# An int8 feed-forward's second pass: the residual add moves to VectorE, part of a conversion to ScalarE

## The chip, the cores and the metric

One core of one Trainium2 chip runs the whole program in one launch. The metric is device microseconds of an execution; the kernel before took 1075.35 us in the median of three runs (1071.76 to 1078.94).

## The reference, cut to what matters

The input x holds 8 sequences of 512 tokens by 256 features. Two rounds of attention and feed-forward are added to it; the change touches only the end of the last of these four layers, an int8-like feed-forward:

```
def _act_fake_quant(x, clip_factor):
    scale = sigmoid(clip_factor) * max(abs(x)) / 127
    return clip(round(x / scale), -128, 127) * scale
xq = _act_fake_quant(x, clip_x)
h  = _act_fake_quant(silu(xq @ Wg.T) * (xq @ Wu.T), clip_down)
x  = x + h @ Wd.T          # 704 hidden features back to 256
```

The scale of h is one number over all 8 sequences, so every product of the first two matrices has to be done before the first h can be rounded. This splits the layer into a first pass (up to h) and a second pass (round h, clamp it, multiply by the down matrix, scale back, add to x, store).

## The kernel before, in words

Each engine has its own program, written out by hand, and semaphores order them. Sequences of 512 tokens are called batches here. x lies in SBUF for the whole kernel as `x_sb` (128 partitions, 32 groups of 256). The hidden features lie in `h_sb` as six blocks for each batch: five of 128 partitions and one of 64, each 512 tokens wide. One batch of the wide part is thus an operand of 128x2560, and of the narrow part one of 64x512 (`PARTS`).

The second pass goes over the 8 batches. For batch n:

- ScalarE (L2003) multiplies h by one over the step and adds the constant 1.5 * 2^23, in place, which rounds it to an integer. It has two instructions for each batch, wide and narrow, and waits for nothing but the scales, so it runs ahead over all batches.
- VectorE, function `integers`: L2079 takes the constant off again, limits at +127 and writes bf16 into `hq` (two slots, by turns); L2084 then limits at -128, in place. Each has a wide and a narrow instruction. Before them stands a wait for the matmuls of batch n-2, which read the same slot.
- TensorE (L2144) does the down product in 24 matmuls of 256 columns, each with its own weights, 12 for each half of 256 tokens. Half 0 writes PSUM bank `ps_o[0]` and half 1 `ps_o[1]`; the trace calls both d_g. Each half waits until VectorE has emptied its bank for the batch before.
- VectorE, function `scale_out` (L2071), multiplies each half by the output step into `scaled`, which lies in the buffer that the trace calls c_sb. In VectorE's order `scale_out` of batch n-1 comes after `integers` of batch n.
- GpSimd (L1951) adds each half of `scaled` to `x_sb`.
- SyncE (L1935) waits for both adds of a batch and stores 512 KB by DMA.

`steps` runs a step function over the batches: two of them written straight, three turns of a loop with two each, then what is left over. `wait` leaves out a wait for a count of zero or less.

Of the kernel before, what the change touches and what calls it, by code (L numbers as in the profile page):

```python
# [12 lines left out]
ACT = mybir.ActivationFunctionType  # L13
# [3 lines left out]
P = 128  # L17
B, S, D = 8, 512, 256
# [9 lines left out]
TB = S // P  # L28
# [15 lines left out]
QMAX = 127.0  # L44
# [42 lines left out]
def wait(eng, sem, value):  # L87

    if isinstance(value, int) and value <= 0:
        return  # L90
    eng.wait_ge(sem, value)


def steps(eng, step, count, per, ahead, behind):

    last = (count - ahead) // per
    for o in range(-ahead, per):
        step(Tile(0, o, per, count))
    with eng.Fori(1, last) as it:
        for o in range(per):  # L100
            step(Tile(it, o, per, count))
    for o in range(count - per * last + behind):
        step(Tile(last, o, per, count))
# [1752 lines left out]
def input_norm(nc, act, m, b):  # L1856

    for n in range(b * TB, (b + 1) * TB):
        nc.scalar.activation(m.c_sb[:, n, :], m.x_sb[:, n, :], ACT.Identity, bias=m.nmr[:, n:n + 1],  # L1859
                             scale=m.rstd[:, n:n + 1]).then_inc(m.y_normed, 1)  # L1860
# [20 lines left out]
def int8_ffn(nc, A, m, out):  # L1881

    with ExitStack() as ctx:  # L1883
        def sb(name, shape, dt=F32):
            return ctx.enter_context(nc.sbuf_tensor(name, shape, dt))

        RING = 3
        h_sb = sb("h_sb", [P, B, IB * S])
# [3 lines left out]
        scaled = flat[:, 0:4 * D].rearrange("p (u k d) -> p u k d", u=2, d=D)  # L1892
# [4 lines left out]
        hq = sb("hq", [P, 2, IB * S], BF16)  # L1897
# [6 lines left out]
        magic = sb("magic", [P, 2])  # L1904
# [10 lines left out]
        turned, stored = m.sem("d_turned"), m.sem("d_stored")  # L1915
        products, silus, hidden, maxed = m.sem("d_products"), m.sem("d_silus"), m.sem("d_hidden"), m.sem("d_maxed")
        h_rounded, h_clamped, h_shifted = m.sem("h_rounded"), m.sem("h_clamped"), m.sem("h_shifted")
        down, outs, added, written = m.sem("d_down"), m.sem("d_outs"), m.sem("d_added"), m.sem("d_written")
        block = ctx.enter_context(nc.Block())
        out_dram = out.rearrange("b (t p) d -> b p t d", p=P)  # L1920
        SIZES = [P] * (IB - 1) + [INNER - (IB - 1) * P]
        PARTS = ((P, 0, IB - 1), (SIZES[-1], IB - 1, IB))
        IN_SCALES, H_SCALES = 5, 9

        def part(ap, rows, lo, hi, t):

            return ap[0:rows, t.n, lo * S:hi * S]

        @block.sync
        def _(sp):  # L1930
            def step(t):
                count = t.times(2, 2)
                count = count if isinstance(count, int) else sp.to_reg(count)
                sp.wait_ge(added, count)
                sp.dma_start(out_dram[t.n], m.x_sb[:, bass.ds(t.times(TB), TB), :]).then_inc(written, 16)  # L1935

            steps(sp, step, B, 2, 0, 0)
            sp.wait_ge(written, 16 * B)

        @block.gpsimd  # L1940
        def _(pool):
            c = Chain(pool, zeroed)
            c.link(nc.gpsimd.memset(magic[:, 0:1], MAGIC))
            c.link(nc.gpsimd.memset(magic[:, 1:2], -MAGIC))
            c.link(nc.gpsimd.memset(h_top[:], 0.0))

            def step(t):
                for half in range(2):
                    wait(pool, outs, t.times(2, half + 1))
                    here = m.x_sb[:, bass.ds(t.times(TB, 2 * half), 2), :]  # L1950
                    nc.gpsimd.tensor_tensor(here, here, scaled[:, half], ALU.add).then_inc(added, 1)  # L1951

            steps(pool, step, B, 2, 0, 0)

        @block.scalar
        def _(act):
            act.wait_ge(m.ln_steps, LN_STEPS * 6)
            act.wait_ge(zeroed, 3)

            for b in range(EARLY, B - 1):  # L1960
                input_norm(nc, act, m, b)

            nc.scalar.activation(magic_silu[:], magic[:, 0:1], ACT.Silu).then_inc(warmed, 1)

            def round_in(t):
                here = y_sb[:, bass.ds(t.times(TB), TB), :]
                nc.scalar.activation(here, here, ACT.Identity, bias=magic[:, 0:1], scale=step_size[:, 0, 1:2]).then_inc(rounded, 1)  # L1967

            def shift_in(t):
                wait(act, clamped, t.times(1, 1))  # L1970
                wait(act, turned, t.times(DC))
                nc.scalar.activation(q[:].rearrange("p t d -> p (t d)"), y_int[:], ACT.Identity, bias=magic[:, 1:2]).then_inc(shifted, 1)

            def store_in(t):
                wait(act, products, t.times(IB, -IB))
                for k in range(DC):
                    wait(act, turned, t.times(DC, k + 1))
                    nc.scalar.activation(qT[:, t.slot, k, :], ps_t[k][:].rearrange("p t d -> p (t d)"), ACT.Copy).then_inc(stored, 1)  # L1978

            def silu_of(t, i):  # L1980
                rows = SIZES[i]
                wait(act, products, t.times(IB, i + 1))
                wait(act, hidden, t.times(IB, i + 1 - RING))
                nc.scalar.activation(silu[0:rows, i % RING, :], ps_g[i % RING][0:rows, :], ACT.Silu, scale=gate_step[0:rows, i:i + 1]).then_inc(silus, 1)  # L1984

            def step(t):
                for i in range(IB):
                    if t.inside():
                        silu_of(t, i)
                    if i == 0 and t.plus(1).inside():  # L1990
                        round_in(t.plus(1))
                    if i == 2 and t.plus(1).inside():
                        shift_in(t.plus(1))
                    if i == 4 and t.plus(1).inside():
                        store_in(t.plus(1))

            act.wait_ge(scales, IN_SCALES)
            steps(act, step, B, 2, 1, 0)

            def down_step(t):  # L2000
                for rows, lo, hi in PARTS:
                    here = part(h_sb, rows, lo, hi, t)
                    nc.scalar.activation(here, here, ACT.Identity, bias=magic[0:rows, 0:1],  # L2003
                                         scale=step_size[0:rows, 1, 1:2]).then_inc(h_rounded, 1)

            act.wait_ge(scales, H_SCALES)
            steps(act, down_step, B, 2, 0, 0)

        @block.vector
        def _(dve):  # L2010
# [57 lines left out]
            def scale_out(t, half):  # L2068
                wait(dve, down, t.times(2, half + 1))
                wait(dve, added, t.times(2, half - 1))  # L2070
                nc.vector.tensor_tensor(scaled[:, half], ps_o[half][:].rearrange("p (k d) -> p k d", d=D),  # L2071
                                        out_step[:].unsqueeze(1).broadcast_to([P, 2, D]), ALU.mult).then_inc(outs, 1)

            def integers(t):

                wait(dve, down, t.times(2, -2))
                for n, (rows, lo, hi) in enumerate(PARTS):
                    wait(dve, h_rounded, t.times(2, n + 1))
                    nc.vector.tensor_scalar(hq[0:rows, t.slot, lo * S:hi * S], part(h_sb, rows, lo, hi, t), -MAGIC, QMAX,  # L2079
                                            ALU.add, ALU.min).then_inc(h_shifted, 1)  # L2080
                for n, (rows, lo, hi) in enumerate(PARTS):
                    here = hq[0:rows, t.slot, lo * S:hi * S]
                    wait(dve, h_shifted, t.times(2, n + 1))
                    nc.vector.tensor_scalar(here, here, -QMAX - 1, None, ALU.max).then_inc(h_clamped, 1)  # L2084

            def down_step(t):
                if t.inside():
                    integers(t)
                if t.plus(-1).inside():
                    for half in range(2):  # L2090
                        scale_out(t.plus(-1), half)

            steps(dve, down_step, B, 2, 0, 1)

        @block.tensor
# [55 lines left out]
def build(nc, A, out, upto=9):  # L2151
    with ExitStack() as ctx:
# [50 lines left out]
        if upto >= 4:  # L2203
            int8_ffn(nc, A, m, out)
        else:
            dump(nc, m, out)
# [44 lines left out]
```

## Time and profile before

| what | value |
|---|---|
| median of three runs | 1075.35 us |
| profiled execution, device time | 1079.3 us |
| span of its trace | 1077.6 us |
| busy share of the span: PE, DVE, ACT, POOL | 79%, 75%, 61%, 38% |
| adds on GpSimd (L1951): first start, last start | 1029.0 us, 1072.7 us |
| matmuls of the down product (L2144) | 192, from 1025.1 us on |
| last DMA issue, time to landing | 1074.3 us, 2.9 us |

The shares are means over four layers with different limits. What the change touches lies in the last 58 us of the span, from about 1019 us on. Times in the trace are counted from the start of the span.

### The profile page before, as it was taken

How to read it: one execution, taken by the hardware profiler on the slowest of the kernel's cores; microseconds unless marked ns; L12 is line 12 of the kernel's file. 1: busy time of each engine (PE TensorE's matmuls, PEld its weight loads, DVE VectorE, ACT ScalarE, POOL GpSimd, SP SyncE). 2: the span in 40 equal slices, each digit the busy share in tenths (PEclk: the TensorE clock that was granted, in tenths of full speed). 3: DMA queues.
4: the chain of work that ended last, by engine and by line, in shares of the span. 5: the costliest groups of instructions: out<-in, count | busy, mean ns of one | idle time of the engine just before them, and what ended most of it. 6: DMA issues, size and time to landing. Idle time of an engine off the chain costs nothing. (4 is left out here: it accounts for less than half of the span.)

```text
span 1077.6 us, 19805 instructions
## 1 busy us (share of the span) xinstructions
PE 853.2 (79%) x6111; PEld 503.1 (47%) x6132; DVE 813.5 (75%) x1512; ACT 657.8 (61%) x1209; POOL 414.8 (38%) x378
## 2 busy tenths in 40 slices
PE   0379999999999985688898779499999997267585
PEld 0235445454455542345555544367666675123242
DVE  5757777778777887378788654748888888869886
ACT  4147777878787664466665255666555557278670
POOL 4455757575666210154445210143333330000056
PEclk9959999999999996699999979589898998589867
DMA  9435343434343300000000020000000000000012
GB/s 319 111 92 128 85 97 78 101 81 95 86 87 90 77 2 1 1 1 1 1 0 1 1 88 6 2 1 1 2 1 0 0 1 1 1 0 1 1 59 97
DMA packets 103493, 48.41 MB, mean 45 GB/s; under 512 B 75384, under 2 KB 98552, under 8 KB 103432
## 3 DMA queue, kind: packets, MB, share of 16 engines
q1 hardware_dynamic: 37384, 43.46, 13.7%
q10 hardware_dynamic: 66048, 4.20, 3.9%
q8 instruction: 31, 0.51, 0.2%
q14 instruction: 30, 0.25, 0.1%
HBM read 34.26 MB, written 12.58 MB: 43 GB/s over the span
## 5 line engine op out<-in xcount | busy, mean ns | idle before, releaser
L571 ACT ACTIVATE probs<-ps_exp,tile_scale 128x512 f32<-128x512 f32 x320 | 210.9, 679 | 86.8 <-PE ps_exp L646 81.6
L386 DVE TENSOR_REDUCE rowmax<-ps_max 128x2 f32<-128x256 f32 (+3 forms) x256 | 201.9, 811 | 29.6 <-PE ps_max L628 28.6
L627 PE MATMUL ps_max<-ks,qs 66*128 66x384 f16 (+3 forms) x512 | 132.9, 315 | 46.8 <-DMA qs<-zeros 26.8
L645 PE MATMUL ps_exp<-qs,ks 66*128 66x384 f16 (+3 forms) x512 | 136.7, 310 | 16.2 <-ACT probs L571 15.7
L1092 POOL TENSOR_TENSOR square<-relu 128x512 f32<-128x512 f32 x64 | 77.3, 1210 | 107.0 <-ACT relu L1060 102.6
L1612 ACT ACTIVATE gate_sb<-c_g,a_t 128x128 f32<-128x128 f32 x256 | 72.8, 368 | 62.3 <-PE c_g L1806 62.0
L628 PE MATMUL ps_max<-mask_qk,ident 128*128 128x128 bf16 x512 | 105.4, 228 | 0.0
L646 PE MATMUL ps_exp<-mask_kq,ident 128*128 128x128 bf16 x512 | 98.6, 224 | 0.0
L645 PEld LDWEIGHTS ps_exp<-qs,ks 66*128 66x128 f16 x512 | 50.9, 99 | 100.1 <-issue 41.4
L659 PE MATMUL ps_out<-probs,vs 128*32 128x512 f32 (+3 forms) x1024 | 92.3, 456 | 2.6 <-issue 1.5
L1796 PE MATMUL c_s<-q_diag,c_xT 128*128 128x512 f32 x128 | 76.3, 680 | 18.3 <-DVE pair L1654 14.2
L627 PEld LDWEIGHTS ps_max<-ks,qs 66*128 66x128 f16 x512 | 51.2, 101 | 81.3 <-issue 31.2
L1120 DVE TENSOR_TENSOR relu<-square,relu 128x512 f16<-128x512 f32 x64 | 58.0, 938 | 35.4 <-ACT relu L1066 35.1
L502 POOL TENSOR_TENSOR att_n<-att,att_rec 128x256 f32<-128x256 f32 x32 | 19.8, 619 | 152.8 <-DVE att_rec L406 152.8
L1555 POOL TENSOR_TENSOR q_diag<-c_xT,own 128x2048 f32<-128x2048 f32 x15 | 55.4, 3697 | 54.3 <-ACT c_xT L1604 39.9
L1060 ACT ACTIVATE relu<-b_h,fc_scale 128x512 f32<-128x512 f32 x64 | 43.8, 684 | 52.8 <-remote 27.5
L1654 DVE TENSOR_TENSOR pair<-c_s,gate_sb 128x512 f32<-128x512 f32 x64 | 43.8, 684 | 39.0 <-ACT gate_sb L1612 22.3
L1817 PE MATMUL c_in<-vals,pair 128*128 128x33 f32 x512 | 67.7, 278 | 5.5 <-DVE total L1688 4.6
L1192 PE MATMUL b_o<-pj_w,relu 128*128 128x256 bf16 x512 | 63.9, 282 | 9.9 <-DVE relu L1120 9.8
L1951 POOL TENSOR_TENSOR x_sb<-x_sb,c_sb 128x512 f32 (+1 forms) x16 | 31.4, 1978 | 103.6 <-DVE c_sb L2071 103.6
L1817 PEld LDWEIGHTS c_in<-vals,pair 128*128 128x128 f32 x512 | 66.0, 202 | 7.8 <-DVE pair L1654 5.1
L1192 PEld LDWEIGHTS b_o<-pj_w,relu 128*128 128x128 f16 x512 | 50.9, 101 | 25.1 <-DVE relu L1120 9.0
(350 smaller groups left out, 1976.0 us busy)
## 6 DMA issues: line engine op xcount, KB each, us to landing
scratch<-parts SPq DMA_DIRECT2D x128, 64.0 KB, 2.5
qs<-scratch SPq DMA_DIRECT2D x64, 128.0 KB
ks<-scratch SPq DMA_DIRECT2D x64, 128.0 KB
c_sb<-in_ctx SPq DMA_DIRECT2D x8, 512.0 KB, 8.8
x_sb<-in_x SPq DMA_DIRECT2D x8, 512.0 KB, 8.8
vs<-in_ctx ACTq DMA_DIRECT2D x32, 128.0 KB, 3.3
out<-x_sb SPq DMA_DIRECT2D x8, 512.0 KB, 2.9
qs<-maxparts SPq DMA_DIRECT2D x64, 4.0 KB, 1.7
```

Of the source, the lines that this page charges most:

```text
L386: nc.vector.tensor_reduce(rowmax[:, t.slot2, :].rearrange("p (g i) -> p g i", i=QB)[:, 2 * h:2 * h + 2, i], ps_max[n % 2][:, :, 0:P * (i + ...
L571: nc.scalar.activation(probs[:, prob_slot(t, e), :], ps_exp[e % 2][:], ACT.Exp, scale=tile_scale[:, t.slot:t.slot + 1]).then_inc(exp_done, 1)
L627: nc.tensor.matmul(o, qs[:, t.slot, g, P * i:P * (i + 1)], ks[:, t.slot, g, 0:P * (i + 1)], start=True, stop=False)
L628: last = nc.tensor.matmul(o[:, P * i:P * (i + 1)], ident16[:], mask_qk[:], start=False, stop=True)
L645: nc.tensor.matmul(o, ks[:, t.slot, g, P * j:P * (j + 1)], qs[:, t.slot, g, P * j:POS], start=True, stop=False)
L646: last = nc.tensor.matmul(o[:, 0:P], ident16[:], mask_kq[:], start=False, stop=True)
L659: last = nc.tensor.matmul(ps_out[2 * AD * g:2 * AD * (g + 1), P * j:POS], vs[:, t.slot, g * QB + j, :], probs[:, prob_slot(t, e), col:col ...
L1092: nc.gpsimd.tensor_tensor(sq[:, n % 4, :], r[:, n % 4, :], r[:, n % 4, :], ALU.mult).then_inc(squares, 1)
L1192: last = nc.tensor.matmul(ps_o[half][:, i % 2, :], r2[:, t.slot, k, n, i * P:(i + 1) * P], m.pj_w[:, n, :], start=(k == 0 and n == 0), sto ...
L1612: last = nc.scalar.activation(gate_sb[:, u % 2, g, :], ps_g[u % 2][:, g, :], ACT.Exp, bias=m.a_t[:, j, bass.ds(t.row(HH * k + g), 1)])
L1796: nc.tensor.matmul(ps_s[u % 2][:], xT[:, t.slot, DC + k, cols], q_diag[:, t.slot, k, :, cols], start=True, stop=True).then_inc(scored, 1)
L1817: last = nc.tensor.matmul(ps_in[:, h * W:(h + 1) * W], pair[:, u % 4, g, :], vals[:, t.slot, j, h, :], start=True, stop=True)
```

## The change

GpSimd's loop of adds goes away; GpSimd keeps its three fills at the start of the layer. VectorE gets a function `add_out`, which adds each half of `scaled` to `x_sb` behind both `scale_out`s of the batch. ScalarE gets a third instruction for each batch: it takes the constant off blocks 0 and 1 (128x1024) and writes them as bf16 into `hq`, behind a wait for the matmuls of batch n-2 and for its own wide rounding. VectorE's wide conversion is left with blocks 2 to 4 (128x1536). As ScalarE does not limit, the second VectorE instruction now limits on both sides, over all blocks, behind a wait for ScalarE's blocks. ScalarE's loop is written out straight over the 8 batches.

```diff
+        act_shifted = m.sem("h_act_shifted")
...
+        ACT_SHIFTS = 2
...
-            def step(t):
-                for half in range(2):
-                    wait(pool, outs, t.times(2, half + 1))
-                    here = m.x_sb[:, bass.ds(t.times(TB, 2 * half), 2), :]
-                    nc.gpsimd.tensor_tensor(here, here, scaled[:, half], ALU.add).then_inc(added, 1)
-
-            steps(pool, step, B, 2, 0, 0)
...
+                wait(act, down, t.times(2, -2))
+                wait(act, h_rounded, t.times(2, 1))
+                nc.scalar.activation(hq[:, t.slot, 0:ACT_SHIFTS * S], part(h_sb, P, 0, ACT_SHIFTS, t), ACT.Identity,
+                                     bias=magic[:, 1:2]).then_inc(act_shifted, 1)
+
             act.wait_ge(scales, H_SCALES)
-            steps(act, down_step, B, 2, 0, 0)
+            for b in range(B):
+                down_step(Tile(0, b, 2, B))
...
+            def add_out(t, half):
+
+                wait(dve, outs, t.times(2, half + 1))
+                here = m.x_sb[:, bass.ds(t.times(TB, 2 * half), 2), :]
+                nc.vector.tensor_tensor(here, here, scaled[:, half], ALU.add).then_inc(added, 1)
+
             def integers(t):
 
                 wait(dve, down, t.times(2, -2))
                 for n, (rows, lo, hi) in enumerate(PARTS):
+                    lo = max(lo, ACT_SHIFTS)
                     wait(dve, h_rounded, t.times(2, n + 1))
...
                 for n, (rows, lo, hi) in enumerate(PARTS):
                     here = hq[0:rows, t.slot, lo * S:hi * S]
+                    if n == 0:
+                        wait(dve, act_shifted, t.times(1, 1))
                     wait(dve, h_shifted, t.times(2, n + 1))
-                    nc.vector.tensor_scalar(here, here, -QMAX - 1, None, ALU.max).then_inc(h_clamped, 1)
+                    nc.vector.tensor_scalar(here, here, QMAX, -QMAX - 1, ALU.min, ALU.max).then_inc(h_clamped, 1)
...
                     for half in range(2):
                         scale_out(t.plus(-1), half)
+                    for half in range(2):
+                        add_out(t.plus(-1), half)
```

## Rows read from the trace of the kernel before

**Rows 1.** The chain that ended last, its end: start us, length us, engine, tile, line.

```profile
1060.27 2.81 DVE hq L2079 x2
...
1063.74 1.25 DVE hq L2084
1065.01 0.69 DVE c_sb L2071
1065.74 6.11 PE d_g L2144 x24
1071.87 0.70 DVE c_sb L2071
1072.75 1.25 POOL x_sb L1951
```

**Rows 2.** VectorE in order of time, 1017 us to the end: start, length, line, operation.

```profile
1022.21 1.82 DVE L2079 TENSOR_SCALAR hq<-h_sb 128x2560 bf16<-128x2560 f32 x2 [2.66 <-ACT h_sb L2003]
1023.95 1.01 DVE L2084 TENSOR_SCALAR hq<-hq 128x2560 bf16<-128x2560 bf16 x2
...
1040.30 1.01 DVE L2084 TENSOR_SCALAR hq<-hq 128x2560 bf16<-128x2560 bf16 x2
1041.24 1.27 DVE L2071 TENSOR_TENSOR c_sb<-d_g,out_step 128x512 f32<-128x512 f32 x2
1042.43 2.88 DVE L2079 TENSOR_SCALAR hq<-h_sb 128x2560 bf16 x2
1045.24 2.08 DVE L2084 TENSOR_SCALAR hq<-hq 128x2560 bf16<-128x2560 bf16 x2
...
1065.01 1.27 DVE L2071 TENSOR_TENSOR c_sb<-d_g,out_step 128x512 f32<-128x512 f32 x2
```

**Rows 3.** VectorE's conversions by shape, 1017 us to the end: busy us, mean ns | idle.

```profile
L2079 DVE TENSOR_SCALAR hq<-h_sb 64x512 bf16 x6 | 8.9, 1483 | 0.0
L2079 DVE TENSOR_SCALAR hq<-h_sb 128x2560 bf16<-128x2560 f32 x2 | 3.0, 1494 | 2.9 <-ACT h_sb L2003 2.9
L2079 DVE TENSOR_SCALAR hq<-h_sb 64x512 bf16<-64x512 f32 x2 | 0.8, 412 | 0.0
```

**Rows 4.** GpSimd, ScalarE, TensorE and SyncE's queue in order of time.

```profile
1019.58 25.05 ACT L2003 ACTIVATE h_sb<-h_sb,magic,step_size 128x2560 f32<-128x2560 f32 x16 [5.34 <-DVE out_step L2064]
1025.11 11.03 PE L2144 MATMUL d_g<-down_w,hq 128*128 128x256 bf16 x48 [6.67 <-DVE hq L2084]
1031.99 2.45 POOL L1951 TENSOR_TENSOR x_sb<-x_sb,c_sb 128x512 f32<-128x512 f32 x1 [1.67 <-DVE c_sb L2071]
1034.46 40.19 SPq L1935 DMA_DIRECT2D out<-x_sb  x8
1041.97 9.67 PE L2144 MATMUL d_g<-down_w,hq 128*128 128x256 bf16 x48 [2.13 <-DVE c_sb L2071]
```

**Rows 5.** Three other lines, each alone: instructions, duration ns min/median/max, starts us, forms.

```profile
L1129 DVE TENSOR_TENSOR x_sb<-x_sb,scaled x16: 691/693/1148, 484.4 to 616.6; 128x512 f32<-128x512 f32 x8, 128x512 f32 x8
L1972 ACT ACTIVATE q<-y_int,magic x8: 1148/1148/1149, 946.8 to 1003.0; 128x1024 bf16<-128x1024 f32 x8
L2032 DVE TENSOR_SCALAR y_int<-c_sb x8: 676/684/694, 946.1 to 1002.3; 128x1024 f32<-128x1024 f32 x4, 128x1024 f32 x4
```

**Rows 6.** Stretches: length, busy us (instructions) of PE, PEld, DVE, ACT, POOL; PE clock, DMA.

```profile
954.00:1012.00 58.00, 46.22 (x228) 17.65 (x230) 58.00 (x94) 48.26 (x72) 0.00 (x0) 1.00 0.00 1
1034.00:1035.00 1.00, 1.00 (x6) 0.53 (x6) 1.00 (x2) 1.00 (x2) 0.44 (x1) 0.69 0.00 0
1036.30:1039.90 3.60, 3.52 (x24) 2.00 (x24) 3.60 (x3) 3.60 (x3) 3.57 (x2) 1.00 0.18 61
1039.90:1041.90 2.00, 0.00 (x0) 0.00 (x0) 2.00 (x5) 2.00 (x3) 0.19 (x1) 0.89 0.40 142
1041.90:1045.00 3.10, 3.03 (x13) 1.39 (x14) 3.10 (x4) 2.73 (x2) 2.88 (x2) 0.50 0.22 78
1058.60:1059.70 1.10, 0.08 (x1) 0.00 (x0) 1.10 (x3) 0.00 (x0) 0.33 (x1) 1.00 0.00 0
```

## The prediction

> **What bounds the kernel now.** I read the chain of waits from its end first. In the second pass it goes through VectorE's two conversions and its scaling, batch after batch, and enters TensorE's matmuls only for the last batch; behind those come one scaling and GpSimd's last add [rows 1]. So VectorE sets the beat. VectorE in order of time confirms it: the runs of it shown from 1040.30 us on tell no idle, and from the scaling that starts at 1041.24 us to the one at 1065.01 us four batches take 23.77 us, 5.94 each [rows 2]. TensorE needs 3.52 us for a batch at full clock and 6.1 at 1.2 GHz [rows 1, 6]. ScalarE rounds 8 batches in 25.05 us, 3.13 each, and is through long before the end [rows 4].
>
> The second view to read is how long the same instruction takes. In batches 0 and 1, with no add of GpSimd under way, the narrow conversion takes 0.41 us; in the six later ones 1.48 [rows 3]. GpSimd's add of batch 0's second half, at 1031.99 to 1034.44 us [rows 4], lies over the first of them. No output DMA had been issued by then (the first at 1034.46, rows 4), and ScalarE was busy in batches 0 and 1 as well, so I take the adds as what holds VectorE up. Undisturbed, the two conversions take 1.74 us from start to start (1022.21 to 1023.95), the two clamps 0.94 and the two scalings 1.19 (1040.30, 1041.24, 1042.43) [rows 2]: 3.87 for a batch. The other 2.07 of the 5.94 is the disturbance.
>
> **The change part by part.** Durations come from the profiled execution, 1079.3 us with a span of 1077.6; that run lies 3.95 above the median of 1075.35, so I take off the gain from the median.
>
> *GpSimd's adds leave.* VectorE's 2.07 us per batch goes. Bounds: nothing, if something else stretches it (a rival below), and all of it.
>
> *The adds on VectorE.* The same operation on the same shapes, x plus a scaled buffer, has a row: 0.693 us median, 1.148 at most [rows 5]. Instructions back to back overlap a little (two scalings of 0.67 or so start 0.60 apart, rows 1 and 2), so two adds cost 1.23; with the worst duration 2.3. I take 1.23, as GpSimd, which worked beside that line, is silent here. Their waits are for scalings that lie one or more instructions back on VectorE itself: nothing.
>
> *A smaller wide conversion.* 0.412 for 512 and 1.494 for 2560 elements [rows 3] give 0.53 ns per element; 1024 fewer save 0.54.
>
> *ScalarE's blocks.* 128x1024 from f32 to bf16 with the same function and bias has its row, 1.148 us [rows 5]. With 3.13 of rounding a batch takes 4.2 of ScalarE, under VectorE's new beat below. The new wait for the matmuls of batch n-2 now stands ahead of the next rounding, so I follow it. Blocks 0 and 1 of batch 0 are through at about 1023.9, where the first clamp starts today (1023.95); those of batch 1 at 1028.1, so its clamps end a us or so later than now, while TensorE is busy with batch 0 until 1031.1. From then on ScalarE is some 2 us ahead of the clamp that waits. Behind that clamp stand the scalings, and TensorE for them. Cost: nothing while that lead holds; without it, what is missing comes on every beat.
>
> *The two-sided clamp.* No row shows a second limit on bf16. On f32, min and max over 1024 elements took 0.684 [rows 5], the rate of the conversions. Ends: no change, and the rate of the adds, one 0.693 for each 512 elements, so 3.47 and 0.69 for a pair that now takes 0.94. I take no change, since L2079 also does two operations at the fast rate.
>
> *Straight loop on ScalarE, no loop on GpSimd, SP's queue.* ScalarE's issue is hidden by its lead; SP waits for the same count and issues the same 8 DMAs. Nothing.
>
> **The sum.** VectorE's beat: 3.87 - 0.54 + 1.23 = 4.56. Batches 0 to 2 on TensorE are bound as now by the low clock: batch 1 ends at 1036.14 [rows 4]. Then VectorE does a scaling (0.60), two adds (1.23), conversions (1.20), clamps (0.94), a scaling (0.67), with 0.3 for the hand-overs: batch 3 starts at 1041.1, where it started at 1041.97 [rows 4]. Four beats later batch 7 starts at 1059.3, not 1065.74 [rows 1]: 6.4 gained.
>
> The last batch ran 6.1 us at 1.2 GHz [rows 1]. The granted clock rose to full at 1034.4 after TensorE had been busy since 1025.11, and fell back when it had idled 2.0 us between batches [rows 4, 6]. With the new beat it idles 4.56 - 3.52 = 1.04. An idle of that size, 1058.6 to 1059.7, left it at full clock, and the first pass ran 58 us at full clock with TensorE 80% busy (46.22 of 58) [rows 6]; here it would be 77%. So I take 3.52 for the last batch: 2.6 more. At the end a scaling and two adds (1.9) replace a scaling, a hand-over and an add (1071.87 to 1074.0, 2.1): 0.2. Together 9.2 us: 1075.35 - 9.2 = **1066.2**.
>
> Two rows speak of VectorE's overlap: scalings that last 0.67 to 0.69 start 0.60 apart [rows 1, 2]. The Trainium skill, "VectorE: DVE Perf Modes", section "The DRAIN you can't avoid", says that the next operation does not start until the pipe is empty, though one that is not held starts earlier. By the first half of that the durations would add up; the trace disagrees with it at every pair.
>
> **The rivals.**
>
> 1. *TensorE's clock keeps falling in the gaps.* For it: it fell behind the gap at 1040 us, and the last batch ran low too [rows 1, 6]. Against: that gap was 2 us, the new ones are half of it. Then batches 3, 5 and 7 take 6.1 and the others a beat of 4.56: starts 1041.1, 1047.2, 1051.8, 1057.9, 1062.5; 1068.6 and 2.0 to the last add, not 1074.0: 3.4 gained, **1072.0**.
>
> 2. *VectorE's instructions don't overlap.* Durations end to end make: 0.95 + 0.41 for the conversions, 1.1 for the clamps (1.01 with their overlap), 1.34 and 1.39 for scalings and adds, 5.2 a beat; batch 3 starts 0.5 later and batch 7 at 1062.4: 6 gained, **1069.3**. The pairs above speak against it. It is what the first half of the skill's rule on the drain would make of this kernel.
>
> 3. *Slower: the two-sided clamp loses the fast rate.* Place: L2084, on the beat. It decides once the pair takes over 0.94 + 1.38 = 2.3 us, for then the beat passes 5.94. At the far end of 4.16 the beat is 7.8, batch 3 starts at 1044.3, batch 7 at 1075.5, TensorE is at the low clock after such gaps, and the last add ends at 1083.7: 9.7 lost, **1085**. Against: the rows of min and max, and of two operations in L2079.
>
> 4. *It doesn't do what it says: the long conversions are not GpSimd's doing.* Then the beat is 5.94 - 0.54 + 1.23 = 6.63: 3.9 lost, **1079**. Against: the add that lies over the first long one.
>
> 5. *TensorE stays at 1.2 GHz all through*, as in the first two batches: 1025.1 and 8 times 6.05, 2.1 for the end: 1.5 lost, **1077**. Against: it rose after 9.3 busy us, and those are the same.
>
> **How the numbers follow.** Chances: forecast 0.60, rivals in their order 0.25, 0.03, 0.04, 0.04, 0.04. Runs of one kernel spread by 3.6 to each side, so the forecast's own range is 1062.6 to 1069.8. With most of rival 1 and half that spread above it the range is 1062.5 to 1074.5, which leaves out some 2 in 10. One per cent is 10.75 us, about what a measurement of this kernel tells from no change. Faster by more than that needs 1064.6: a quarter or so of the forecast's cases, 0.16. Slower by more needs all of rival 3, 0.02. Within: 0.82.
>
> **What would show it.** In the trace after: the narrow conversion at 0.41 in all 8 batches, the wide at 0.95, adds of 0.69, a clamp pair of 1.01; the scalings of the last batches 4.56 apart; a clock of 1.00 from 1034 us to the end, with a last batch of 3.52; no idle of VectorE that ScalarE's blocks end after batch 1. Adds above 1 us, a clamp above 2, or VectorE waiting for ScalarE in every batch would make the forecast wrong.

## The result and the profile after

The changed kernel takes 1064.31 us in the median of 19 runs (1060.35 to 1073.26), the kernel before, on the same chips, 1074.01 (1069.44 to 1081.91). The ratio is 0.9911, 95% interval 0.9892 to 0.9929: 9.6 us of 1074. That is faster, clear of no change, but by less than one per cent, where the prediction had put most of its chances. The forecast was 9.2 us and 1066.2.

Single executions of one kernel differ by some 10 us. As far as the traces tell, that lies ahead of the second pass: the output step starts between 1009.9 and 1023.2 us in the traces below, while two traces of the changed kernel agree within 0.5 us on the pass. So I measure the pass inside one trace, from the start of the output step (VectorE, `out_step`) to the end of the span: 58.41 us before (1019.19 to 1077.6), 48.35 after (1015.95 to 1064.3), 10.06 less.

VectorE after, in order of time (start, length, line, operation, idle before it), which answers [rows 2]:

```profile
1020.63 1.02 DVE L2093 TENSOR_SCALAR hq<-hq 128x2560 bf16<-128x2560 bf16 x2 [0.39 <-ACT hq L2002]
...
1024.79 1.02 DVE L2093 TENSOR_SCALAR hq<-hq 128x2560 bf16<-128x2560 bf16 x2 [0.46 <-ACT hq L2002]
...
1036.40 1.27 DVE L2071 TENSOR_TENSOR c_sb<-d_g,out_step 128x512 f32<-128x512 f32 x2
1037.60 1.28 DVE L2078 TENSOR_TENSOR x_sb<-x_sb,c_sb 128x512 f32 x2
1038.80 1.28 DVE L2086 TENSOR_SCALAR hq<-h_sb 128x1536 bf16 x2
1040.01 1.01 DVE L2093 TENSOR_SCALAR hq<-hq 128x2560 bf16<-128x2560 bf16 x2
1040.94 1.27 DVE L2071 TENSOR_TENSOR c_sb<-d_g,out_step 128x512 f32<-128x512 f32 x2
```

One beat is 1040.94 - 1036.40 = 4.54 us: 1.20 for two scalings, 1.20 for two adds, 1.21 for two conversions, 0.93 for two clamps. ScalarE's blocks hold up the clamp in batches 0 and 1 alone. The same groups of instructions by shape (busy us, mean ns of one | idle), to be held against [rows 3, 5]:

```profile
L2078 DVE TENSOR_TENSOR x_sb<-x_sb,c_sb 128x512 f32 x12 | 7.7, 675 | 0.0
L2093 DVE TENSOR_SCALAR hq<-hq 128x2560 bf16<-128x2560 bf16 x8 | 6.5, 815 | 0.8 <-ACT hq L2002 0.8
L2086 DVE TENSOR_SCALAR hq<-h_sb 128x1536 bf16 x6 | 5.7, 947 | 0.0
L2086 DVE TENSOR_SCALAR hq<-h_sb 64x512 bf16 x6 | 2.5, 411 | 0.0
```

The narrow conversion is back at 0.41 us in the loop, where it took 1.48 beside GpSimd's adds [rows 3]. TensorE after, in order of time (idle before it in brackets):

```profile
1021.80 9.61 PE L2155 MATMUL d_g<-down_w,hq 128*128 128x256 bf16 x48 [6.61 <-DVE hq L2093]
1032.59 3.52 PE L2155 MATMUL d_g<-down_w,hq 128*128 128x256 bf16 x24 [1.18 <-DVE c_sb L2071]
1037.14 3.52 PE L2155 MATMUL d_g<-down_w,hq 128*128 128x256 bf16 x24 [1.02 <-DVE c_sb L2071]
...
1055.30 3.52 PE L2155 MATMUL d_g<-down_w,hq 128*128 128x256 bf16 x24 [1.02 <-DVE c_sb L2071]
```

Every batch from 2 on takes 3.52 us with 1.02 to 1.18 idle before it. The clock in three stretches (length, busy us of PE, PEld, DVE, ACT, POOL, then PE clock):

```profile
1025.00:1028.00 3.00, 3.00 (x14) 1.37 (x13) 1.50 (x4) 2.96 (x3) 0.00 (x0) 0.50 0.02 5
1028.00:1029.00 1.00, 1.00 (x9) 0.62 (x8) 1.00 (x2) 1.00 (x2) 0.00 (x0) 0.99 0.00 0
1037.10:1058.90 21.80, 17.62 (x120) 9.99 (x120) 20.67 (x37) 13.07 (x10) 0.00 (x0) 1.00 0.32 107
```

It rose from half (1.2 GHz) to full (2.4 GHz) at about 1028.0, 6.2 us after TensorE began, and stayed up to the last matmul. The pass by stretches, one trace each; the kernels of the experiments stand beside it:

| kernel | output step to batch 2 | batch 2 to batch 7 | batch 7 to the last scaling | to the end | pass |
|---|---|---|---|---|---|
| before | 17.12 | 29.43 | 6.13 | 5.73 | 58.41 |
| changed | 16.64 | 22.71 | 3.56 | 5.44 | 48.35 |
| adds on VectorE alone | 17.24 | 25.55 | 5.03 | 5.44 | 53.26 |
| ScalarE's blocks alone | 16.51 | 26.89 | 3.56 | 5.75 | 52.71 |
| changed, GpSimd busy beside | 17.49 | 29.41 | 6.13 | 6.36 | 59.39 |
| changed, three blocks | 16.72 | 22.16 | 3.56 | 5.51 | 47.95 |
| changed, warmed | 15.06 | 22.71 | 3.56 | 5.45 | 46.78 |
| before, filled | 17.11 | 29.70 | 3.56 | 5.70 | 56.07 |
| adds on VectorE alone, filled | 17.25 | 25.37 | 3.57 | 5.44 | 51.63 |
| the best version | 14.68 | 21.90 | 3.56 | 4.04 | 44.18 |

(Starts of TensorE's batches 2 and 7 and of the last scaling, taken from the timelines; "before" 1036.31, 1065.74 and 1071.87.) The 10.06 us are 0.48 ahead of batch 2, 6.72 on five beats, 2.57 in the last batch and 0.29 at the end.

### The profile page after: what moved, and what is told of

Its sections match the earlier page's. It is cut to its first block and busy times, and to the rows that moved or that the text cites. A ratio compares the mean times of both kernels' runs of the same rounds, so it can differ in the third digit from the quotient of the medians.

```text
span 1064.3 us, 19816 instructions
## 1 busy us (share of the span) xinstructions
PE 845.2 (79%) x6132; PEld 499.4 (47%) x6132; DVE 807.7 (76%) x1528; ACT 666.6 (63%) x1217; POOL 383.2 (36%) x362
## 5 line engine op out<-in xcount | busy, mean ns | idle before, releaser
L628 PEld LDWEIGHTS ps_max<-mask_qk,ident 128*128 128x128 bf16 x512 | 51.8, 101 | 0.0
```

Of the source, the lines that this page charges most:

```text
L628: last = nc.tensor.matmul(o[:, P * i:P * (i + 1)], ident16[:], mask_qk[:], start=False, stop=True)
```

## The experiments

The theory: GpSimd's adds stretched VectorE, VectorE set the beat, and a shorter beat leaves TensorE gaps so short that it keeps the full clock. Rivals: ScalarE's share carries the gain; the residual's hand-over and not GpSimd's work was the cost; the clock changes nothing.

**Adds on VectorE alone.** Against the kernel before, GpSimd's loop goes and VectorE's `add_out` comes:

```diff
-            steps(pool, step, B, 2, 0, 0)
...
+                    for half in range(2):
+                        add_out(t.plus(-1), half)
```

> The adds on VectorE alone: GpSimd does nothing in the pass, ScalarE converts nothing, the clamps stay one-sided. Theory (GpSimd's adds cost VectorE 2.07 us a batch, the adds themselves 1.20, the smaller conversion gives 0.54): beat 4.54 + 0.54 = 5.08 us, narrow conversion 0.41, TensorE idle 1.56 us between batches. Batch 7 starts some 4.5 us earlier than before; 4.7 us gained (1069.3) if the clock falls in such gaps as rival 1 had it, 7 us (1067) if it holds. Rival (ScalarE's share carries the gain): 0 to 2 us gained, 1072 to 1074.

Measured: ratio 0.9962 (0.9938 to 0.9985), pass 53.26, 5.15 less than before. The beat is 5.11 (scalings at 1026.45 and 1052.00, five beats). TensorE:

```profile
1027.18 3.53 PE L2144 MATMUL d_g<-down_w,hq 128*128 128x256 bf16 x24 [0.26 <-DVE c_sb L2063]
1032.26 8.60 PE L2144 MATMUL d_g<-down_w,hq 128*128 128x256 bf16 x48 [1.55 <-DVE c_sb L2063]
1042.49 8.60 PE L2144 MATMUL d_g<-down_w,hq 128*128 128x256 bf16 x48 [1.64 <-DVE c_sb L2063]
1052.73 4.99 PE L2144 MATMUL d_g<-down_w,hq 128*128 128x256 bf16 x24 [1.64 <-DVE c_sb L2063]
```

Two batches together take 8.60 and not 7.0, and the last 4.99 and not 3.52: behind each of the gaps of 1.55 to 1.64 us the clock fell, as in the stretch behind the first of them:

```profile
1030.71:1032.26 1.55, 0.00 (x1) 0.01 (x1) 1.55 (x4) 1.55 (x3) 0.00 (x0) 1.00 0.48 159
1032.26:1036.00 3.74, 3.74 (x17) 1.85 (x17) 3.74 (x6) 3.11 (x2) 0.00 (x0) 0.54 0.19 67
```

So the case with a falling clock (4.7 us) came, and the beat is as the theory had it; the ratio's interval is 1.6 to 6.7 us.

**ScalarE's blocks and the two-sided clamp alone.** Against the changed kernel, GpSimd's adds are back and VectorE's are gone:

```diff
+            steps(pool, step, B, 2, 0, 0)
...
-                    for half in range(2):
-                        add_out(t.plus(-1), half)
```

> ScalarE's blocks and the two-sided clamp alone; GpSimd goes on adding. Theory: the narrow conversion stays at 1.48 us, the beat goes from 5.94 to about 5.4, 5 beats give 2.7 us: 1071; TensorE's idle is 1.9 us and the last batch is at the low clock as before. Rival (ScalarE's share carries the gain): beat 4.6, 1065. Second rival (GpSimd's adds fill whatever VectorE leaves, so a shorter conversion only moves the blocking): beat 5.9, 1074.

Measured: ratio 0.9954 (0.9929 to 0.998), pass 52.71, 5.70 less than before. VectorE's conversions by shape, and TensorE's last batch:

```profile
L2088 DVE TENSOR_SCALAR hq<-h_sb 64x512 bf16 x6 | 8.9, 1487 | 0.0
L2088 DVE TENSOR_SCALAR hq<-h_sb 128x1536 bf16 x6 | 6.5, 1081 | 0.0
```
```profile
1055.89 3.52 PE L2155 MATMUL d_g<-down_w,hq 128*128 128x256 bf16 x24 [0.84 <-DVE c_sb L2079]
```

The narrow conversion stays at 1.49 and the five beats give 2.54, as expected. The miss is the last batch, which found the full clock: another 2.57. Batch 5 began at the low clock; batch 6 followed it at once at full clock, so the gap ahead of the last batch was 0.84. On which batch the low clock falls is a matter of this one trace; the interval of the ratio (2.1 to 7.6 us) takes in the gain with and without the last batch.

**GpSimd busy beside the changed kernel.** Against the changed kernel:

```diff
+            def step(t):
+                for half in range(2):
+                    wait(pool, outs, t.times(2, half + 1))
+                    wait(pool, beside, t.times(2, half - 1))
+                    nc.gpsimd.tensor_tensor(spare[:, half], spare[:, half], spare[:, half], ALU.add).then_inc(beside, 1)
+
+            steps(pool, step, B, 2, 0, 0)
```

> The changed kernel, and besides it GpSimd adds a spare buffer to itself (same shapes, released by the same scalings, nothing waits for it). Theory (it is GpSimd's reading and writing at the same time that stretches VectorE, not that the residual is handed over): narrow conversion 1.48 us, VectorE's own adds up to 1.15, beat 6.6 to 7.2, TensorE idle over 2 us and low clock by turns; batch 7 starts 10 to 13 us later than in the changed kernel: 1075 to 1080. Rival (the hand-over or something else than GpSimd's work): beat stays 4.54, 1064.

Measured: ratio 1.0029 (0.9996 to 1.0061): the whole gain is gone. The pass is 59.39, 11.0 longer than the changed kernel's. VectorE's adds and narrow conversions, and GpSimd's adds, by shape:

```profile
L1955 POOL TENSOR_TENSOR c_sb<-c_sb 128x512 f32<-128x512 f32 x16 | 19.8, 1254 | 115.6 <-DVE c_sb L2081 115.6
L2088 DVE TENSOR_TENSOR x_sb<-x_sb,c_sb 128x512 f32 x12 | 15.5, 1330 | 0.0
...
L2096 DVE TENSOR_SCALAR hq<-h_sb 64x512 bf16 x6 | 2.5, 409 | 0.0
```

No other engine waits for GpSimd here and nothing is handed over, and the beat is back at 5.88 (29.41 for five; 29.43 in the kernel before). So it is GpSimd's work itself that VectorE pays for. The expectation missed where: the conversions stayed at 0.41, and VectorE's adds went from 0.68 to 1.33, as GpSimd, released by the scalings, was through before the conversions came. Two operations of 0.65 more make 1.3 a beat, not 2 to 2.7.

**Three blocks on ScalarE.**

```diff
-        ACT_SHIFTS = 2
+        ACT_SHIFTS = 3
```

> ScalarE converts three of six blocks. Theory: VectorE's own work falls to 4.27 us a batch, but ScalarE's cycle rises from 4.16 to 4.16 + 0.43 = 4.6 us and takes over the beat; VectorE waits for ScalarE's blocks in every batch, some 0.3 us; 1064 to 1065, no change. Rival (VectorE stays the bound as ScalarE runs ahead): beat 4.27, 1.4 us gained, 1063.

Measured: ratio 0.9901 (0.9871 to 0.9931), pass 47.95, 0.4 less than the changed kernel's. A late beat on VectorE:

```profile
1052.35 1.02 DVE L2093 TENSOR_SCALAR hq<-hq 128x2560 bf16<-128x2560 bf16 x2 [0.23 <-ACT hq L2002]
```

The first beats are 4.27, then ScalarE's lead is used up and VectorE waits 0.23 for it (beat 4.59, scalings at 1048.71 and 1053.30). With two blocks VectorE sets the beat, with three ScalarE does.

**Warmed.** The changed kernel, in which TensorE does 28 matmuls that nobody reads while it waits for the first clamps.

```diff
             spread_top(1)
+            for i in range(28):
+                nc.tensor.matmul(ps_u[i % RING][:, 0:D], qT[:, 0, 0, 0:P], m.down_w[:, i % (IB - 1), :], start=True, stop=True)
             pe.wait_ge(scales, H_SCALES)
```

> The changed kernel with 28 matmuls more ahead of the pass, whose product nobody reads, in the time in which TensorE waits for the first clamps. Theory (batches 0 and 1 are bound by the low clock): TensorE starts batch 0 at full clock, batch 2 starts some 1.6 us earlier against the start of the pass, bound by VectorE's batch then; the beat stays 4.54. 1.6 us gained on the changed kernel: 1062.7. Rival (the start is bound by ScalarE and VectorE anyway, or the extra matmuls hold up the first batch): 1064 to 1065.

Measured: ratio 0.9889 (0.9848 to 0.993), which alone does not tell it from the changed kernel; the pass is 46.78, 1.57 less, all of it ahead of batch 2 (15.06 for 16.64). TensorE:

```profile
1018.86 4.56 PE L2146 MATMUL d_u<-down_w,qT 128*128 128x256 bf16 x28
1025.67 3.51 PE L2157 MATMUL d_g<-down_w,hq 128*128 128x256 bf16 x24 [2.25 <-DVE hq L2093]
1030.43 3.51 PE L2157 MATMUL d_g<-down_w,hq 128*128 128x256 bf16 x24 [1.24 <-DVE c_sb L2071]
```

**The kernel before, filled.** 12 such matmuls behind each of batches 2 to 7, nothing else.

```diff
                     last.then_inc(down, 1)
+                if not isinstance(t.it, int):
+                    for i in range(12):
+                        nc.tensor.matmul(ps_u[i % RING][:, 0:D], qT[:, 0, 0, 0:P], m.down_w[:, i % (IB - 1), :], start=True, stop=True)
```

> The kernel before with 12 matmuls more behind each of batches 2 to 7, whose product nobody reads, in TensorE's idle time; all else as before. It puts a price on the clock alone. Theory: VectorE's beat stays 5.9 us, the clock holds from batch 2 on, the last batch takes 3.52 and not 6.09: 2.6 us gained, 1070 to 1071. Rival (the low clock is hidden, or the extra matmuls are in the way): 1073 or above.

Measured: ratio 0.9967 (0.994 to 0.9994), pass 56.07, 2.34 less. The last batch at full clock, 3.52 for 6.09:

```profile
1061.14 3.52 PE L2144 MATMUL d_g<-down_w,hq 128*128 128x256 bf16 x24 [1.06 <-DVE c_sb L2071]
```

That is the price of the clock alone in the kernel before. It lies in the last batch (2.57); the five beats gain nothing from the full clock (29.70 for 29.43), as VectorE covers TensorE there.

**Adds on VectorE alone, filled.** The first experiment with 8 such matmuls behind each batch.

> The adds on VectorE alone, as in the first experiment (beat 5.08, TensorE idle 1.55 us, clock falling by turns), with 8 matmuls more behind each of batches 2 to 7 in TensorE's idle time. Theory (what that experiment lacks to 7 us is the clock, which falls in its gaps): beat 5.08, last batch 3.52, 6.5 to 7 us gained on the kernel before: 1066 to 1067. Rival (it lacks the shorter conversion for another reason): 1069 as without them.

Measured: ratio 0.9926 (0.9904 to 0.9949), pass 51.63, 6.78 less than before and 1.63 less than without them:

```profile
1060.72 3.52 PE L2144 MATMUL d_g<-down_w,hq 128*128 128x256 bf16 x24 [0.57 <-DVE c_sb L2063]
...
1065.79 3.52 PE L2144 MATMUL d_g<-down_w,hq 128*128 128x256 bf16 x24 [0.57 <-DVE c_sb L2063]
```

Of the 1.63, 1.46 lie in the last batch and 0.18 on the beats. So what the adds alone lack to 6.8 is the clock.

**What the runs point to, first try.** The changed kernel, warmed, and with these changes; for the last batch SyncE also stores by halves:

```diff
-        ACT_SHIFTS = 2
+        ACT_SHIFTS = (2, 3)
...
-            act.wait_ge(scales, H_SCALES)
+            act.wait_ge(scales, H_SCALES - 1)
...
+                    else:
+                        for half in range(2):
+                            scale_out(t.plus(-1), half)
+                            add_out(t.plus(-1), half)
```

> The changed kernel with what the runs point to: the 28 matmuls ahead of the pass; ScalarE converts two and three blocks by turns, which evens its cycle (4.16 and 4.58) with VectorE's beat (4.54 and 4.27); ScalarE starts when the step is known and does not wait for the output step (0.38 us); the last batch is added and stored by halves, the first of them under the matmuls of the second. Theory: 1.6 + 0.7 + 0.4 + 0.9 us: 3.5 gained on the changed kernel, 1060.5 to 1061. Rival (these hide behind each other, the first batches above all): 1062 to 1064.

Measured: ratio 0.9898 (0.986 to 0.9936), no better than the changed kernel by the runs; pass 45.22, 3.13 less. TensorE, and two stretches:

```profile
1023.74 3.51 PE L2166 MATMUL d_g<-down_w,hq 128*128 128x256 bf16 x24 [1.87 <-DVE hq L2097]
1028.93 8.40 PE L2166 MATMUL d_g<-down_w,hq 128*128 128x256 bf16 x48 [1.67 <-DVE c_sb L2075]
```
```profile
1027.30:1028.90 1.60, 0.00 (x0) 0.01 (x1) 1.60 (x4) 1.60 (x1) 0.00 (x0) 1.00 0.00 0
1028.90:1032.00 3.10, 3.07 (x17) 1.60 (x17) 3.10 (x6) 3.10 (x4) 0.00 (x0) 0.72 0.16 55
```

Three blocks in batch 1 made its clamp wait 1.05 us for ScalarE (0.46 with two), the gap ahead of batch 1 grew from the warmed kernel's 1.24 to 1.67, and the clock fell.

**The same with two blocks in batches 0 and 1, beside the changed kernel again.** (The "seventh experiment" below is the version just above.)

> The changed kernel again, beside the next one on the same chip. All theories: 0.990 to 0.992 of the kernel before, the beat 4.54 us, full clock from batch 2 on, the pass (from the output step to the end) 48.3 us long.

> The version of the seventh experiment, but with two blocks on ScalarE in batches 0 and 1 and then two and three by turns, so that TensorE's gap behind batch 0 is 1.2 us and not 1.7. Theory (the clock fell in that longer gap): full clock in all 8 batches, batch 2 starts 1.2 us earlier than there, the pass is 44 us long, 4.3 less than the changed kernel's: about 1060, 0.987 of the kernel before. Rival (the clock falls there whatever the gap): 45.2 us as before, 1061.

Measured, on one chip: the changed kernel again 1067.33 us, ratio 0.9917 (0.9882 to 0.9952), pass 48.83; the new version 1058.79, ratio **0.9845** (0.9802 to 0.9888), pass 44.18. It beats both kernels: the kernel before by its interval, the changed one by 4.2 to 4.7 us in the pass. Its median is 8.5 us lower than the changed kernel's on that chip, more than the pass accounts for. All eight batches ran at full clock, each in 3.51 to 3.53 us; the first three:

```profile
1023.69 3.51 PE L2168 MATMUL d_g<-down_w,hq 128*128 128x256 bf16 x24 [1.85 <-DVE hq L2099]
1028.45 3.51 PE L2168 MATMUL d_g<-down_w,hq 128*128 128x256 bf16 x24 [1.25 <-DVE c_sb L2077]
1032.90 3.52 PE L2168 MATMUL d_g<-down_w,hq 128*128 128x256 bf16 x24 [0.94 <-DVE c_sb L2077]
```

## Why the prediction held, and where a step missed

The number came out closer than the method can tell: single executions of the kernel before spread over 12 us, and 0.7 us of the pass's gain came from a step that missed (the fifth point below).

- **VectorE sets the beat; GpSimd's adds stretch it.** Held, and shown by the busy GpSimd, which took the gain away with no wait on it. Rival 4 is out. One reading was wrong: in the kernel before the chain enters TensorE's matmuls for batch 3 too, not only for the last. The first row below is of that chain; the second shows VectorE's wait behind that batch, which ran at the low clock. It cost VectorE 0.17 us, once:

```profile
1041.97 6.10 PE d_g L2144 x24
1048.09 0.69 DVE L2071 TENSOR_TENSOR c_sb<-d_g,out_step 128x512 f32<-128x512 f32 x1 [0.17 <-PE d_g L2144]
```

- **The terms.** Add 0.675 for 0.693, two of them 1.20 for 1.23; narrow 0.411 and wide 0.947 for 0.41 and 0.95; two-sided clamp 0.815 where the one-sided took 0.81, so rival 3 is out. Beat 4.54 for 4.56.
- **Overlap.** Adds that last 0.68 start 0.60 apart, like the scalings. Rival 2, by which the beat were 5.2, is out. The Trainium skill, "VectorE: DVE Perf Modes", "The DRAIN you can't avoid", has both cases; the pairs that follow each other at once in this pass start like the one that is not held.
- **The clock holds.** Held: 3.52 for the last batch, 1.02 us idle. Rival 1's mechanism is real and near: with the adds alone the gap is 1.55 and the clock falls. So the blocks on ScalarE, costed at 0.54 a beat, are worth more than that. They take the gap to 1.02. With them 4.91 us of the pass are gained on the adds alone: 2.84 on the beats, 1.47 in the last batch, 0.60 ahead of batch 2, where the clock's rise differs from trace to trace. The forecast had the two effects but not that this part buys the clock. Alone the two parts gained 5.15 and 5.70 us of the pass, 10.85 in sum; together they gained 10.06, mainly because the last batch's clock is gained only once.
- **Batches 0 to 2 as now: the step that missed.** The clock rose 6.2 us after TensorE began, not 9.3, and batch 3 started 21.2 us after the output step, where the forecast had 21.9. That is 0.7 of the 0.9 us that the pass gained more than forecast. (In [rows 6] the clock of 0.69 puts the rise of the kernel before at 1034.6, not 1034.4: half a clock up to there and full behind it gives that mean. So it is 9.5 us.) The change does not ensure the earlier rise: in the changed kernel's second trace the clock rose after 9.6 us, the three batches 0 to 2 ran 14.53 us in one piece and the pass was 0.48 longer, against what was expected of it. Without extra matmuls ahead, it rose after 5.8 to 6.2 us in the other four traces with ScalarE's blocks and after 9.5 to 9.6 in the four without them; whether the change makes the early rise likelier stays open. Rival 5 is out, as the clock rose in every trace.
- **ScalarE's lead.** Held: waits of 0.39 and 0.46 in batches 0 and 1, none after. Its own new wait costs 0.2 to 0.3 us in batches 5 to 7 and nobody waits for that:

```profile
1045.24 1.15 ACT L2002 ACTIVATE hq<-h_sb,magic 128x1024 bf16<-128x1024 f32 x1 [0.27 <-PE d_g L2155]
```

- **The end.** 0.29 for 0.2.

## What to carry to other kernels

Price an idle engine's help by what it does to the busy one: GpSimd's adds ran off VectorE's queue and still cost it 2.07 us a batch, where doing them itself cost 1.20. Look for the same instruction at two durations and for what runs beside the longer ones. When VectorE feeds TensorE, a cut of half a microsecond on the beat can decide whether the clock falls in the gaps, so measure a change in two parts whole, and not as the sum of its parts; matmuls that nobody reads put a price on the clock and can keep it up.

## What the runs showed of the hardware

GpSimd's adds lengthened different VectorE instructions as they fell: conversions from SBUF (0.41 to 1.49), clamps (the narrow one, 0.28 to 1.34), and adds with two inputs in SBUF (0.68 to 1.33), but not the scalings, which read PSUM: 0.678 without GpSimd in the changed kernel and 0.677 beside its spare adds. The Trainium skill, "SBUF — State Buffer", "Who interferes with whom", says that an instruction with two inputs in SBUF contends with a GpSimd instruction that reads SBUF, while one with a single input there and outside the two-port modes does not; the traces agree on both. The conversions and clamps have a single input in SBUF and were held up; which mode they run in no view here shows.

When the long instructions ended tells that they waited for an add of GpSimd and then ran at their usual pace, rather than ran slowly. In the kernel before all six long narrow conversions ended 0.28 us behind the end of an add, and the three long narrow clamps 0.15 behind one. Beside the spare adds VectorE's adds ended 0.55 behind. That is each time what the instruction takes alone (0.41, 0.28, 0.68) less 0.13. GpSimd's adds got longer too: 1.26 us alone, 2.2 to 2.9 where a wide conversion or clamp of VectorE ran beside them. One of the clamps, which ends at 1059.07, and the two adds ahead of its end, which end at 1058.92:

```profile
1053.85 5.07 POOL L1951 TENSOR_TENSOR x_sb<-x_sb,c_sb 128x512 f32 x2 [2.01 <-DVE c_sb L2071]
1057.73 1.34 DVE L2084 TENSOR_SCALAR hq<-hq 64x512 bf16<-64x512 bf16 x1
```

So what an add of GpSimd cost VectorE here hung on where it fell, and not only on how long it was.

The granted clock, once at full, held over gaps of up to 1.26 us and fell behind every gap of 1.55 to 2.48 once batches had been running; yet it held over gaps of 2.25, 1.87 and 1.85 right behind the extra matmuls at the start. So the length of the gap alone does not decide, and what does was not settled.
